# A four-stage graph network on one core: attention and last stage in one block, GpSimd and row statistics reordered

## Chip, cores, metric

The kernel runs on 1 core of one Trainium2 chip. The metric is the time on the device in microseconds, the median of the runs.

## What is computed

x has shape (64, 128, 128): 64 batches b, 128 nodes n, 128 features d. Four stages follow one another, each as x = layernorm(x + stage(x)), with adj a 128 x 128 matrix shared by all batches.

```
x = layernorm(x + L0(x, adj))   # two graph convolutions, then LSTMs over windows of 1 to 4 nodes
x = layernorm(x + L1(x, adj))   # A_hat x, W1, batch norm, relu, W2, batch norm
x = layernorm(x + L2(x, adj))   # graph attention over 256 edges, 4 heads:
    Xq = x @ W_lin.T ; Xv = x @ W_val.T
    e  = sum(leaky_relu(Xq[src] + Xq[dst], 0.2) * a) + log(adj[src, dst] + 1e-8)
    attn = softmax of e over the edges that share src
    Y = (sum over edges of attn * Xv[dst]) @ W_out.T
x = layernorm(x + L3(x, adj))   # M = adj * adj:
    h = relu(M (x W1)) ; h = relu(M (h W2)) ; M (h W3)     # 128 -> 256 -> 512 -> 128
```

## The kernel before

All of x lies in SBUF (`X`), in 16 groups (`NG`) of 4 batches (`GB`), 512 columns a group. Each stage is a software pipeline of slots: in slot i, an engine works on group i - k for the step that is k slots behind. `live(i, k)` says whether there is such a group. The order of an engine's work in a slot is the order of the code in its `slot` function; the engines run by themselves and meet at semaphores. A wait holds everything behind it on its engine. Products that need accuracy are made from a high part (`take_hi`, ScalarE, L123) and a low part (`take_lo`, VectorE, L130), as three passes in `mm3` (L109 to L111).

The attention stage is `l2`. Its first half, slots 0 to about 22 (the slots i), works group by group: ScalarE scales pre2 to `z` (L1165), TensorE transposes it back (L1105), VectorE adds it to X, takes the statistics and aggregates them (L1252, L1244, L980), GpSimd makes the root (`root_rows`, L988 and L990, a power) and normalises X in two operations of 512 columns (L1047, L1050), TensorE transposes X (L1090), ScalarE and VectorE take xt's parts, TensorE multiplies by the query and value weights (the QV product, L109 to L111, into one pair of PSUM banks that V and q are then read from), ScalarE and VectorE take V's and q's parts, TensorE sums q over each edge's ends (L1082), ScalarE applies the leaky ReLU (L1171), TensorE scores (L1126). In slots 14 to 18 and again 22 to 26 (`SOFT`), the softmax of one half of the groups is made: a scan for the maximum on VectorE (L1209, L1212), a subtraction on GpSimd (L1064), the exponential on ScalarE (L1183), two scans and a reciprocal on VectorE (L1217 to L1223), a product on GpSimd (L1068), a transpose on TensorE (L1151). In each slot GpSimd has these behind its normalisation or root of the slot.

The second half, j = i - 19, takes V by edge (L1119, L1120), weighs it (L1236), sums it per node (L1143) into `y` (L1188), multiplies by W_out (L117), adds it to X (L1273), and takes the statistics. The normalised X is written by ScalarE, four operations of 128 columns a group (L1193) with a bias `below` that VectorE makes (L1286).

The last stage is `l3`, a block of its own: it starts when all engines have ended `l2`. Its order is one list:

```
ORDER = [(0, 0), (3, 0), LAST, (3, 1), (1, 0), (1, 1), (3, 2), (3, 3), (2, 0), (2, 1), NEXT, (4, 0)]
```

(s, k) is part k of product s: 0 makes ax = M X (L117), 1 multiplies by W1, 2 by M again (L1354), 3 by W2, 4 by W3 (L1364), LAST by M. ScalarE's relu is at L1408. VectorE adds the result to X and takes statistics (`add_and_count`, L740, L744); GpSimd makes mean and scale from them in nine operations of 4 columns (`group_stats`, L752 to L761, L1451, L1453); NEXT is the normalisation on VectorE (L1424), one slot later, into `res`, which one DMA of 256 KB per group stores.

Of the kernel before, what the change touches and what calls it, by code (L numbers as in the profile page):

```python
# [16 lines left out]

# [119 lines left out]
def build(nc, x, xt, adj, gnn_w, lstm_w, whole_w, late_w, vecs, bg0, bg1, src, dst, out):  # L137
    with ExitStack() as ctx:
# [44 lines left out]
        with nc.sbuf_tensor("pre2", [128, B, T], F32, side="right") as m.pre2:  # L183
            with pre1:
                l1_second(nc, m)
            l2(nc, m)
        l3(nc, m, out)


# [803 lines left out]
def l2(nc, m):  # L993


    with ExitStack() as ctx:
# [3 lines left out]
        def sem(name):  # L1000
# [26 lines left out]
        made, scaled, back, added, counted, gathered, guarded, ready, centred, normed = [sem(f"d_{n}") for n in (  # L1027
            "made", "scaled", "back", "added", "counted", "gathered", "guarded", "ready", "centred", "normed")]
# [8 lines left out]
        SLOTS = FIRST + NG + 4  # L1037
        SOFT = (NG // 2 + 6, NG + 6)

        with nc.Block() as block:  # L1040
            @block.gpsimd
            def _(pool):
                def normalise(g):
                    x2 = X[:, g, :].rearrange("p (b d) -> p b d", b=GB)
                    mean, rstd = [mv[:, g * GB:(g + 1) * GB, k].unsqueeze(2).broadcast_to([128, GB, D]) for k in range(2)]
                    root_rows(nc, pool, mv, power, g, gathered, guarded, ready)
                    nc.gpsimd.tensor_tensor(x2, x2, mean, ALU.subtract).then_inc(centred, 1)  # L1047
                    pool.wait_ge(centred, g + 1)
# [5 lines left out]
                for i in range(SLOTS):  # L1054
                    j = i - FIRST
                    if live(i, 1):
                        normalise(i - 1)
                    if live(j, 2):
                        root_rows(nc, pool, m.mv, power, j - 2, gathered2, guarded2, ready2)
                    for k in range(2):  # L1060
# [4 lines left out]
                        if i == SOFT[k] + 4:  # L1065

                            pool.wait_ge(shared, 2 * k + 2)
                            nc.gpsimd.tensor_tensor(se[:, k, :], se[:, k, :], top[:, :], ALU.mult).then_inc(shared, 1)  # L1068

            @block.tensor  # L1070
            def _(pe):
                def slot(i, parity):
# [12 lines left out]
                    if live(i, 3):  # L1085
                        pe.wait_ge(normed, i - 2)
# [59 lines left out]
                    for k in range(2):  # L1146
                        if i == SOFT[k] + 4:
# [5 lines left out]
                            last.then_inc(attn_t, 1)  # L1153
                for i in range(SLOTS):
# [3 lines left out]
            def _(act):  # L1158
                def slot(i, parity):
                    u = (parity + 1) % 2  # L1160
                    j = i - FIRST
                    if live(i, 0):
# [3 lines left out]
                                             scale=m.bn2[:, 0:1]).then_inc(scaled, 1)  # L1166
                    if live(i, 6):
# [21 lines left out]
                    if live(j, 4):  # L1189
# [5 lines left out]
                        last.then_inc(m.normed, 1)  # L1195
                for i in range(SLOTS):
# [3 lines left out]
            def _(v):  # L1200
# [46 lines left out]
                def slot(i, parity):  # L1247
                    u = (parity + 1) % 2
                    j = i - FIRST
                    if live(i, 1):  # L1250
# [41 lines left out]
def l3(nc, m, out):  # L1292

    with ExitStack() as ctx:
        def sb(name, shape, dt=F32):
# [207 lines left out]
```

## Time and profile before

| | before |
|---|---|
| median of 3 runs | 865.84 us (864.63 to 866.37) |
| profiled execution | 865.93 us, its span 863.8 us |
| busy, share of the span | TensorE 766.4 us (89%), VectorE 539.2 (62%), ScalarE 447.7 (52%), GpSimd 237.7 (28%) |
| mean granted TensorE clock | 0.959 of full |
| stores of the result | 16 of 256 KB, 2.3 us to landing (median) |

A busy share is an average over stages with different limits. The times of the rows below are microseconds from the span's start; PE is TensorE, DVE VectorE, ACT ScalarE, POOL GpSimd. PEclk is the granted clock of TensorE as a share of 2.4 GHz. What stands in brackets at the end of a row is the idle time of the engine just before and what ended it. Attention lies at 461 to 621 us, the last stage behind it.

### The profile page before, as it was taken

How to read it: one execution, taken by the hardware profiler on the slowest of the kernel's cores; microseconds unless marked ns; L12 is line 12 of the kernel's file. 1: busy time of each engine (PE TensorE's matmuls, PEld its weight loads, DVE VectorE, ACT ScalarE, POOL GpSimd, SP SyncE). 2: the span in 40 equal slices, each digit the busy share in tenths (PEclk: the TensorE clock that was granted, in tenths of full speed). 3: DMA queues.
4: the chain of work that ended last, by engine and by line, in shares of the span. 5: the costliest groups of instructions: out<-in, count | busy, mean ns of one | idle time of the engine just before them, and what ended most of it. 6: DMA issues, size and time to landing. Idle time of an engine off the chain costs nothing. (4 is left out here: it accounts for less than half of the span.)

```text
span 863.8 us, 12631 instructions
## 1 busy us (share of the span) xinstructions
PE 766.4 (89%) x4589; PEld 645.2 (75%) x4589; DVE 539.2 (62%) x1304; ACT 447.7 (52%) x784; POOL 237.7 (28%) x459
## 2 busy tenths in 40 slices
PE   2999988999999998588695899979699999999994
PEld 2899766889998887455233777879589999999893
DVE  4466697777777677699586778678422434333333
ACT  1233886666666565355583677245544344443431
POOL 1023363221110010766004676133202121211212
PEclk9999999999999999699896999989899999999998
DMA  4321700000000000000000000000000000000001
GB/s 153 98 74 38 223 0 1 1 0 2 1 1 1 0 1 1 0 1 1 1 0 1 1 1 2 1 1 2 1 1 1 25 14 25 13 25 19 19 25 38
DMA packets 14653, 17.54 MB, mean 20 GB/s; under 512 B 1152, under 2 KB 10112, under 8 KB 14464
## 3 DMA queue, kind: packets, MB, share of 16 engines
q1 hardware_dynamic: 14592, 16.74, 6.4%
q8 instruction: 37, 0.61, 0.3%
q14 instruction: 24, 0.20, 0.1%
HBM read 12.54 MB, written 4.19 MB: 19 GB/s over the span
## 5 line engine op out<-in xcount | busy, mean ns | idle before, releaser
L686 ACT ACTIVATE gates<-ps,lbias 128x512 f32<-128x512 f32 (+1 forms) x252 | 146.1, 638 | 19.5 <-PE ps L111 13.6
L628 POOL TENSOR_TENSOR H<-hf,H 128x512 fp32r<-128x512 f32 (+1 forms) x36 | 55.3, 1537 | 205.2 <-DVE H L706 205.2
L109 PE MATMUL ps<-H,lstm 128*128 128x512 f32 (+1 forms) x252 | 94.8, 376 | 7.5 <-ACT gates L686 5.3
L111 PE MATMUL ps<-H,lstm 128*128 128x512 f32 (+1 forms) x252 | 93.8, 372 | 0.0
L1408 ACT ACTIVATE f_h<-ps 128x512 f32<-128x512 f32 x96 | 57.5, 599 | 69.7 <-PE ps L111 66.2
L110 PE MATMUL ps<-H,lstm 128*128 128x512 f32 (+1 forms) x252 | 93.5, 371 | 0.0
L699 DVE TENSOR_TENSOR hf<-gates,tanc 128x512 f32<-128x512 f32 (+1 forms) x72 | 59.9, 832 | 38.8 <-ACT tanc L675 31.1
L130 DVE TENSOR_TENSOR f_a<-ps,f_a 128x512 fp32r<-128x512 f32 x32 | 22.1, 692 | 94.7 <-ACT f_a L123 94.7
L675 ACT ACTIVATE tanc<-cell 128x512 f32<-128x512 f32 (+1 forms) x72 | 42.1, 585 | 59.0 <-DVE cell L732 55.6
L109 PEld LDWEIGHTS ps<-H,lstm 128*128 128x128 f32 x252 | 48.2, 191 | 18.9 <-ACT gates L686 6.5
L1364 PE MATMUL ps<-whole,f_h 128*128 128x128 f32 x512 | 59.9, 275 | 0.7 <-ACT f_h L1408 0.7
L1364 PEld LDWEIGHTS ps<-whole,f_h 128*128 128x128 f32 x512 | 58.4, 192 | 1.1 <-ACT f_h L1408 1.1
L109 PE MATMUL ps<-hs,lstm 128*128 128x512 f32 (+1 forms) x144 | 52.1, 362 | 2.3 <-DVE hs L709 2.3
L111 PEld LDWEIGHTS ps<-H,lstm 128*128 128x128 f32 x252 | 48.0, 191 | 7.7
L110 PEld LDWEIGHTS ps<-H,lstm 128*128 128x128 f32 x252 | 48.3, 192 | 7.2
L752 POOL TENSOR_TENSOR f_ln<-f_stats 128x4 f32<-128x4 f32 x16 | 3.5, 216 | 181.5 <-DVE f_stats L744 181.5
L109 PE MATMUL ps<-f_a,late 128*128 128x512 f32 x128 | 52.1, 407 | 0.5 <-DVE f_a L130 0.5
L111 PE MATMUL ps<-hs,lstm 128*128 128x512 f32 (+1 forms) x144 | 51.6, 358 | 0.0
L110 PE MATMUL ps<-hs,lstm 128*128 128x512 f32 (+1 forms) x144 | 51.5, 357 | 0.0
L111 PE MATMUL ps<-f_a,late 128*128 128x512 f32 x128 | 50.7, 396 | 0.0
L110 PE MATMUL ps<-f_a,late 128*128 128x512 f32 x128 | 50.6, 395 | 0.0
L970 PE MATMUL ps<-c_hid,whole 128*128 128x512 f32 x64 | 30.8, 644 | 7.2 <-ACT c_hid L940 7.2
(228 smaller groups left out, 1868.6 us busy)
## 6 DMA issues: line engine op xcount, KB each, us to landing
xt<-in_xt SPq DMA_DIRECT2D x16, 256.0 KB, 2.7
out<-f_res SPq DMA_DIRECT2D x16, 256.0 KB, 2.3
lraw<-in_lstm_w SPq DMA_DIRECT2D x1, 2048.0 KB, 9.3
late_raw<-in_late_w SPq DMA_DIRECT2D x1, 768.0 KB, 4.3
whole<-in_whole_w SPq DMA_DIRECT2D x1, 576.0 KB, 4.2
gnn<-in_gnn_w SPq DMA_DIRECT2D x1, 192.0 KB, 2.3
row_i<-in_src SPq DMA_DIRECT2D x1, 128.0 KB, 3.5
row_i<-in_dst SPq DMA_DIRECT2D x1, 128.0 KB, 3.7
```

The source lines that it names most:

```text
L109: nc.tensor.matmul(out, wh, xh, start=start, stop=False)
L110: nc.tensor.matmul(out, wh, xl, start=False, stop=False)
L111: return nc.tensor.matmul(out, wl, xh, start=False, stop=stop)
L130: return nc.vector.tensor_tensor(out, psum, f32(hi), ALU.subtract)
L628: nc.gpsimd.tensor_tensor(lo_, cols(c, hf[:, c.q, 0:c.n]), f32(hi_), ALU.subtract).then_inc(H_done, 1)
L675: nc.scalar.activation(tanc[:, c.q, 0:c.n], cell[:, c.q, 0:c.n], ACT.Tanh).then_inc(tanh_done, 1)
L686: nc.scalar.activation(gates[:, c.q, g, 0:c.n], ps[:, 4 * c.q + g, 0:c.n], ACT.Tanh if g == 2 else ACT.Sigmoid, bias=m.lbias[:, col:col + ...
L699: nc.vector.tensor_tensor(hf[:, q, 0:c.n], gates[:, q, 3, 0:c.n], tanc[:, q, 0:c.n], ALU.mult).then_inc(h_raw, 1)
L752: nc.gpsimd.tensor_tensor(mean_, S[:, g, :, 1], S[:, g, :, 4], ALU.add)
L970: last = nc.tensor.matmul(ps[:, q, :], whole(m, "L1W2", t), hid[:, q, t, :], start=t == 0, stop=t == 1)
L1364: last = nc.tensor.matmul(ob, h2[:, t, c], whole(m, "L3W3", t), start=t == 0, stop=t == 3)
L1408: nc.scalar.activation(BUF[s][:, k, :], ps[:, BANK[s][k], :], ACT.Relu).then_inc(hi[s], 1)
```

## The change

Five things are changed.

1. `l2` and `l3` become one block, `l2_l3`. `l3` now returns the parts of its slots for each engine, and slot i of the block runs slot i - 37 of the last stage from i = 37 (`L3`) on. In a slot TensorE, ScalarE and GpSimd have the last stage's work behind attention's, VectorE has it ahead. All steps of the last stage are one slot earlier in its own count, and the second part of product 3 waits once for attention's last read of its bank. The large buffers of the last stage lie where `pre2` was (`over_pre2`).
2. The two GpSimd operations of each softmax half stand first in their slot.
3. Groups 0, 2 and 4 (`ON_ACT`) are normalised, between the second stage and attention, by four ScalarE operations in place of two of GpSimd. VectorE makes their bias at the end of slot g + 1, ScalarE normalises in slot g + 2 behind `z`.
4. In the last stage the row statistics are aggregated by VectorE (`gather_rows`, four operations), and GpSimd makes only the root (`root_rows`, two operations in place of nine).
5. A group's result is stored as two DMAs of 128 KB, the first after two of the four column blocks.

```diff
             def _(pool):
                 def normalise(g):
...
                     root_rows(nc, pool, mv, power, g, gathered, guarded, ready)
+                    if g in ON_ACT:
+                        return
                     nc.gpsimd.tensor_tensor(x2, x2, mean, ALU.subtract).then_inc(centred, 1)
-                    pool.wait_ge(centred, g + 1)
+                    pool.wait_ge(centred, g + 1 - len([n for n in ON_ACT if n < g]))
...
                 for i in range(SLOTS):
                     j = i - FIRST
+                    for k in range(2):
+                        if i == SOFT[k] + 1:
+
+                            pool.wait_ge(soft, 5 * k + 3)
+                            nc.gpsimd.tensor_tensor(se[:, k, :], se[:, k, :], top[:, :], ALU.subtract).then_inc(lowered, 1)
+                        if i == SOFT[k] + 4:
+
+                            pool.wait_ge(shared, 3 * k + 2)
+                            nc.gpsimd.tensor_tensor(se[:, k, :], se[:, k, :], top[:, :], ALU.mult).then_inc(shared, 1)
                     if live(i, 1):
                         normalise(i - 1)
                     if live(j, 2):
                         root_rows(nc, pool, m.mv, power, j - 2, gathered2, guarded2, ready2)
...
+                    if i >= L3:
+                        l3_gpsimd(pool, i - L3)
...
             def _(act):
...
+                    if i - 2 in ON_ACT:
+                        g = i - 2
+                        act.wait_ge(lowered_a, ON_ACT.index(g) + 1)
+                        for b, x in enumerate(group4(X[:, g, :])):
+                            n = g * GB + b
+                            last = nc.scalar.activation(x, x, ACT.Identity, bias=below[:, n:n + 1], scale=mv[:, n, 1:2])
+                        last.then_inc(normed_a, 1)
                     if live(i, 6):
                         act.wait_ge(summed, i - 5)
...
                 def slot(i, parity):
                     u = (parity + 1) % 2
                     j = i - FIRST
+                    if i >= L3:
+                        l3_vector(v, i - L3)
                     if live(i, 1):
                         v.wait_ge(back, i)
...
                     if live(i, 4):
                         take_lo(nc, q[:, parity, LO, :, :], qvp[:, :, Q_, :], q[:, parity, HI, :, :]).then_inc(qvlo, 1)
+                    if i - 1 in ON_ACT:
+                        c = slice((i - 1) * GB, i * GB)
+                        v.wait_ge(ready, i)
+                        nc.vector.scalar_tensor_tensor(out=below[:, c], in0=mv[:, c, 0], scalar=-1.0, in1=mv[:, c, 1],
+                                                       op0=ALU.mult, op1=ALU.mult).then_inc(lowered_a, 1)
...
+    BEHIND = (0, 0, 0, 1, 1)
...
+            elif what == LAST:
+                if live(i, 2):
+                    v.wait_ge(last_prod, i - 1)
+                    add_and_count(nc, v, X, ps[:, LAST_BANK, :], stats, i - 2, added, counted)
+                    gather_rows(nc, v, mv, stats, i - 2, counted, gathered)
...
+    def sync(sp):
+        for g in range(NG):
+            for k in range(2):
+                sp.wait_ge(written, 2 * g + k + 1)
+                half = slice(k * GB // 2, (k + 1) * GB // 2)
+                sp.dma_start(outd[:, g, half, :], res[:, g % 2, :].rearrange("p (b d) -> p b d", b=GB)[:, half, :]
+                             ).then_inc(stored[g % 2], 16)
```

How the instructions stand, first on ScalarE from the start of the attention stage (`d_z` is z, `d_xt`, `V` and `d_q` the high parts, `d_lz` the leaky ReLU). Before:

```order
L1165 ACTIVATE d_z<-pre,bn 128x512 x4
L123 ACTIVATE d_xt<-ps 128x512
L1165 ACTIVATE d_z<-pre,bn 128x512
L123 ACTIVATE d_xt<-ps 128x512
L123 ACTIVATE V<-ps 128x512
L123 ACTIVATE d_q<-ps 128x512
L1165 ACTIVATE d_z<-pre,bn 128x512
L123 ACTIVATE d_xt<-ps 128x512
L123 ACTIVATE V<-ps 128x512
L123 ACTIVATE d_q<-ps 128x512
L1165 ACTIVATE d_z<-pre,bn 128x512
L1171 ACTIVATE d_lz<-ps 128x1024
```

The same place of the change, from slot 4 to the leaky ReLU of slot 6:

```order
L1182 ACTIVATE d_z<-pre,bn 128x512
L1189 ACTIVATE X<-X,e_below,d_mv 128x128 x4
L124 ACTIVATE d_xt<-ps 128x512
L124 ACTIVATE V<-ps 128x512
L124 ACTIVATE d_q<-ps 128x512
L1182 ACTIVATE d_z<-pre,bn 128x512
L124 ACTIVATE d_xt<-ps 128x512
L124 ACTIVATE V<-ps 128x512
L124 ACTIVATE d_q<-ps 128x512
L1182 ACTIVATE d_z<-pre,bn 128x512
L1189 ACTIVATE X<-X,e_below,d_mv 128x128 x4
L1195 ACTIVATE d_lz<-ps 128x1024
```

In slots 4 and 6 the normalisation of X (groups 2 and 4) now stands ahead of the high parts and of the leaky ReLU. Next, GpSimd in slots 15 and 16, around the first half of the softmax (`se` is the score, `s_top` the maximum). Before:

```order
L988 TENSOR_SCALAR d_mv<-d_mv 128x4
L990 TENSOR_TENSOR d_mv<-d_mv,d_power 128x4
L1047 TENSOR_TENSOR X<-X,d_mv 128x512
L1050 TENSOR_TENSOR X<-X,d_mv 128x512
L1064 TENSOR_TENSOR se<-se,s_top 128x256
L988 TENSOR_SCALAR d_mv<-d_mv 128x4
```

The same place of the change:

```order
L1071 TENSOR_TENSOR se<-se,s_top 128x256
L988 TENSOR_SCALAR d_mv<-d_mv 128x4
L990 TENSOR_TENSOR d_mv<-d_mv,d_power 128x4
L1058 TENSOR_TENSOR X<-X,d_mv 128x512
L1061 TENSOR_TENSOR X<-X,d_mv 128x512
L988 TENSOR_SCALAR d_mv<-d_mv 128x4
```

The subtraction stood behind the normalisation of group 14 and now stands ahead of it. Last, VectorE where the stages join (`e_below` is the bias, `f_ax` and `f_a_5228` low parts of the last stage). Before:

```order
L980 BN_AGGR mv<-e_stats 128x2 x4
L1286 SCALAR_TENSOR_TENSOR e_below<-mv 128x4 x2
L1040 UNCONDITIONAL_BRANCH
L1413 UNCONDITIONAL_BRANCH
L130 TENSOR_TENSOR f_ax<-ps,f_ax 128x512
L130 TENSOR_TENSOR f_a<-ps,f_a 128x512 x2
L130 TENSOR_TENSOR f_ax<-ps,f_ax 128x512
```

The change:

```order
L980 BN_AGGR mv<-e_stats 128x2 x4
L1319 SCALAR_TENSOR_TENSOR e_below<-mv 128x4
L131 TENSOR_TENSOR f_ax<-ps,f_ax 128x512
L131 TENSOR_TENSOR f_a_5228<-ps,f_a_5228 128x512 x2
L1319 SCALAR_TENSOR_TENSOR e_below<-mv 128x4
L131 TENSOR_TENSOR f_ax<-ps,f_ax 128x512
```

The bias of group 15 now comes behind the low parts of the last stage's first slot.

## Rows read from the trace of the kernel before

**Rows 1.** Windows: span, length, busy us of PE, PEld, DVE, ACT, POOL, PEclk, DMA:

```profile
483.00:540.00 57.00, 52.63 (x444) 42.50 (x444) 46.78 (x143) 40.76 (x63) 40.70 (x49) 1.00 0.00 1
640.00:850.00 210.00, 209.30 (x1417) 190.16 (x1417) 78.63 (x190) 88.03 (x148) 38.68 (x135) 1.00 0.07 18
```

**Rows 2.** Timeline, attention's first slots: start, length, engine, line, [idle before <- releaser]:

```profile
472.91 1.04 POOL L990 TENSOR_TENSOR d_mv<-d_mv,d_power 128x4 f32<-128x4 f32 x1
...
478.83 0.36 PE L109 MATMUL ps<-late,d_xt 128*128 128x256 f32 x1 [1.15 <-DVE d_q L130]
...
483.03 1.04 POOL L990 TENSOR_TENSOR d_mv<-d_mv,d_power 128x4 f32<-128x4 f32 x1
...
483.35 0.36 PE L109 MATMUL ps<-late,d_xt 128*128 128x256 f32 x1 [0.95 <-DVE d_q L130]
...
486.17 0.69 DVE L130 TENSOR_TENSOR V<-ps,V 128x512 fp32r<-128x512 f32 x1 [0.95 <-ACT d_q L123]
...
487.87 0.36 PE L109 MATMUL ps<-late,d_xt 128*128 128x256 f32 x1 [0.27 <-DVE d_q L130]
```

**Rows 3.** Timeline, slots 25 to 29, second half of the softmax:

```profile
573.54 1.03 POOL L990 TENSOR_TENSOR mv<-mv,d_power 128x4 f32<-128x4 f32 x1
...
577.59 0.73 POOL L1068 TENSOR_TENSOR se<-se,s_top 128x256 f32<-128x256 f32 x1
...
578.37 0.69 PE L1151 MATMUL ps<-ident,se 128*128 128x128 f32 x2 [4.59 <-POOL se L1068]
...
584.77 0.48 PE L1119 MATMUL ps<-V,dstn 128*128 128x512 f32 x1
...
588.40 0.48 PE L1119 MATMUL ps<-V,dstn 128*128 128x512 f32 x1
```

**Rows 4.** Timeline, from the attention stage to the last stage:

```profile
614.76 1.16 PE L117 MATMUL ps<-whole,e_y 128*128 128x128 f32 x8 [0.69 <-ACT e_y L1188]
...
618.05 3.22 ACT L1193 ACTIVATE X<-X,e_below,mv 128x128 f32<-128x128 f32 x8 [0.27 <-DVE e_below L1286]
...
623.66 0.60 ACT L123 ACTIVATE f_ax<-ps 128x512 fp32r<-128x512 f32 x1 [2.39 <-PE ps L117]
...
625.04 0.58 PE L109 MATMUL ps<-late,f_ax 128*128 128x256 f32 x1 [1.41 <-DVE f_ax L130]
```

**Rows 5.** Timeline, slots 15 to 17, first half of the softmax:

```profile
527.93 0.23 POOL L988 TENSOR_SCALAR d_mv<-d_mv 128x4 f32<-128x4 f32 x1 [1.02 <-DVE d_mv L980]
...
528.33 0.68 DVE L1212 TENSOR_TENSOR_SCAN s_top<-pen,s_run 128x256 f32<-128x256 f32 x1
...
530.38 1.04 POOL L1050 TENSOR_TENSOR X<-X,d_mv 128x512 f32<-128x512 f32 x1
...
531.78 0.60 PE L1090 MATMUL ps<-ident,X 128*128 128x128 f32 x4
...
533.08 0.36 PE L109 MATMUL ps<-late,d_xt 128*128 128x256 f32 x1 [0.71 <-DVE d_q L130]
```

**Rows 6.** Windows at the softmax wait and behind the last stage's start, columns as in rows 1:

```profile
575.00:577.00 2.00, 0.00 (x0) 0.00 (x0) 1.19 (x9) 0.95 (x3) 0.65 (x2) 1.00 0.00 0
...
581.00:583.00 2.00, 2.00 (x11) 2.00 (x11) 0.49 (x1) 0.00 (x0) 0.00 (x0) 0.50 0.00 0
...
629.00:631.00 2.00, 2.00 (x21) 2.00 (x20) 0.53 (x1) 0.86 (x2) 0.00 (x0) 1.00 0.00 0
```

**Rows 7.** Timeline, a first turn of the row statistics, and the tail:

```profile
649.59 0.21 POOL L752 TENSOR_TENSOR f_ln<-f_stats 128x4 f32<-128x4 f32 x1 [27.95 <-DVE f_stats L744]
...
855.03 0.87 DVE L744 BATCH_NORM_STATS2 f_stats<-X 128x6 f32<-128x128 f32 x4
...
855.83 1.14 DVE L1424 TENSOR_SCALAR f_res<-X,f_ln 128x128 f32<-128x128 f32 x4
...
856.18 0.29 POOL L752 TENSOR_TENSOR f_ln<-f_stats 128x4 f32<-128x4 f32 x1 [7.42 <-DVE f_stats L744]
...
859.91 1.12 DVE L1424 TENSOR_SCALAR f_res<-X,f_ln 128x128 f32<-128x128 f32 x4 [2.95 <-POOL f_ln L1453]
```

More of the change, by code:

```diff
@@ L18 @@
+import math
 from contextlib import ExitStack
@@ L185, in build @@
                 l1_second(nc, m)
-            l2(nc, m)
-        l3(nc, m, out)
+            l2_l3(nc, m, out)
 def setup(nc, m, xt, adj, gnn_w, lstm_w, vecs, bg0, bg1, src, dst):
@@ L990, in root_rows, with l2_l3 @@
     nc.gpsimd.tensor_tensor(var, var, power[:, :], ALU.pow).then_inc(ready, 1)
-def l2(nc, m):
+def l2_l3(nc, m, out):
     with ExitStack() as ctx:
@@ L1025, in l2 @@
         SUM_BANK, OUT_BANK = 6, 5
-        made, scaled, back, added, counted, gathered, guarded, ready, centred, normed = [sem(f"d_{n}") for n in (
-            "made", "scaled", "back", "added", "counted", "gathered", "guarded", "ready", "centred", "normed")]
+        made, scaled, back, added, counted, gathered, guarded, ready, centred, normed, lowered_a, normed_a = [
+            sem(f"d_{n}") for n in ("made", "scaled", "back", "added", "counted", "gathered", "guarded", "ready", "centred",
+                                    "normed", "lowered_a", "normed_a")]
         turned, thi, tlo, qv, qvhi, qvlo, summed, leaked, scored = [sem(f"d_{n}") for n in (
@@ L1036, in l2, with _ @@
         FIRST = NG + 3
-        SLOTS = FIRST + NG + 4
         SOFT = (NG // 2 + 6, NG + 6)
+        l3_tensor, l3_scalar, l3_vector, l3_gpsimd, l3_sync, L3_DEPTH = l3(nc, m, ctx, out, added2)
+        L3 = FIRST + NG + 2
+        SLOTS = L3 + NG + L3_DEPTH
+        ON_ACT = (0, 2, 4)
         with nc.Block() as block:
+            @block.sync
+            def _(sp):
+                l3_sync(sp)
             @block.gpsimd
@@ L1055, in _ @@
                     j = i - FIRST
[L1056 to L1059, printed above, removed]
                     for k in range(2):
@@ L1065, in _ @@
                         if i == SOFT[k] + 4:
-                            pool.wait_ge(shared, 2 * k + 2)
+                            pool.wait_ge(shared, 3 * k + 2)
                             nc.gpsimd.tensor_tensor(se[:, k, :], se[:, k, :], top[:, :], ALU.mult).then_inc(shared, 1)
+                    if live(i, 1):
+                        normalise(i - 1)
+                    if live(j, 2):
+                        root_rows(nc, pool, m.mv, power, j - 2, gathered2, guarded2, ready2)
+                    if i >= L3:
+                        l3_gpsimd(pool, i - L3)
             @block.tensor
@@ L1085, in slot @@
                     if live(i, 3):
-                        pe.wait_ge(normed, i - 2)
+                        on_act = len([n for n in ON_ACT if n <= i - 3])
+                        wait(pe, normed, i - 2 - on_act)
+                        wait(pe, normed_a, on_act)
                         wait(pe, tlo, i - 3)
@@ L1195, in slot @@
                         last.then_inc(m.normed, 1)
+                    if i >= L3:
+                        l3_scalar(act, i - L3)
                 for i in range(SLOTS):
```

265 lines of the change are left out of this document (119 added, 146 removed).

## The prediction

> **What bounds the kernel now.** I went from the busy time by slices to windows, then to the timeline, since this change touches four places that have different limits. In most of the last stage TensorE is busy without a break at full clock [rows 1]; work of other engines there is free, and what counts is when that stretch starts and how long the tail behind it is. In the first half of the attention stage one turn takes 4.52 us (483.35 to 487.87) [rows 2] and is a ring: the QV product on TensorE, the two high parts on ScalarE, V's low part at 486.17 and then q's on VectorE, and 1.70 us after the former the next QV product, which waited for VectorE. The ring has no slack, so a delay put into it is not won back. In the second half TensorE runs a turn of 3.63 us (584.77 to 588.40) and has one hole of 4.59 us, in which it waits for GpSimd's softmax product [rows 3]. Between the stages the last output product of attention ends at 615.92, and the first large product of the last stage (ax by W1) starts at 625.04 [rows 4]; in these 9.1 us TensorE has only the short product that makes ax. The sum below is made against the profiled execution, 865.93 us (span 863.80 and 2.13 around it); the median of the runs, 865.84, is the same within 0.1. About 0.2%, 1.7 us, is what a measurement of this kernel can tell from no change.
>
> **Start of the attention stage: groups 0, 2 and 4 on ScalarE.** GpSimd loses two 512-column operations for each; ScalarE gets four 128-column ones, 1.61 us a group (3.22 for eight) [rows 4]. But VectorE has to make the bias, and stands in its queue until GpSimd's power is there. ScalarE too waits in its queue, with everything behind it: leaky ReLU, xt's, V's and q's high parts. Group 2: the power ended at 473.95 [rows 2] and comes at about the same time, since GpSimd reaches it as late as before (group 1 waits for VectorE, which was held in slot 1). ScalarE is then busy until 475.7; xt hi (0.60), xt lo (0.69) and the statistics (0.87) follow, with 0.1 of overlap each, and V lo starts at about 477.6; 1.70 later, 479.3, is the QV product, which was at 478.83: +0.5. Group 4: the power ended at 484.07, now 484.6; with the bias ScalarE normalises from 484.8 to 486.4. The leaky ReLU (1.0) begins behind that, at 486.35; xt hi ends at 487.9, xt lo and the statistics at 489.3, V lo starts there in place of 486.17, and QV at 491.0 in place of 487.87: **+3.1** in all, the 0.5 included. From there the ring keeps its 4.52. Group 0 has no ring behind it yet and I cost it at nothing: what it wins (1.6 for 2.1) VectorE's wait takes back. Below, the bound is -0.5 (that win alone); above, three times 1.61, +4.8. I take the worked-out value, since each wait in it is in the order of the queues.
>
> **Softmax, first half (slot 15).** The subtraction stood behind group 14's normalisation and now stands ahead. It waits for VectorE's scan (528.33 + 0.68 = 529.01), while group 14's chain started at 527.93 [rows 5]. Then 0.73 for itself, so that the chain starts at 529.8 and, 3.49 long (527.93 to 531.42), ends at 533.3. TensorE turned this group at 531.78; the transposes (0.60) now put QV at 533.9 in place of 533.08: **+0.8**, once, ahead of the ring's next turn and of the reciprocal. Bounds: 0 if the ring has slack that I don't see, +1.9 if all that GpSimd is late (1.14 + 0.73) goes through. ScalarE's exponential gains nothing, as it had its table load in front of it. The product of this half has nothing beside it on GpSimd.
>
> **Softmax, second half (slots 23 to 26).** The product was held behind group 5's power, which waits for VectorE's next statistics. Now it goes first, when group 4's power ends (573.54 + 1.03 = 574.57). The product takes 0.73, so TensorE gets it at 575.4 in place of 578.37: **-3.0** [rows 3]. In the old run the clock was still full in the window 575 to 577 and was at 0.50 in 581 to 583 [rows 6]; the old stretch from 578.37 to 584.77 took 6.40 us, where an ordinary turn (3.63) and the softmax transposes (0.3, half of the 0.69 that they took at half clock) make 3.9. Back at work at 575.4, TensorE finds its full clock, 2.4 GHz, not 1.2: **-2.5** more. Bounds of the two: -3.0 (the clock falls all the same) and -5.8 (with the 0.3 that TensorE waited after the late exponential).
>
> **One block.** TensorE's first product of the last stage follows at once on the output product (614.76 + 1.16) [rows 4]. But ScalarE takes ax only after group 14's normalisation, in the middle of the pair that starts at 618.05: 618.05 + 1.61 = 619.7, in place of 623.66. So the next product starts at 621.0 in place of 625.04: -4.0. VectorE has the last stage's operations ahead of the bias of group 15, so group 15's 1.61 on ScalarE comes later, in slot 1 of that stage, ahead of ax of group 1; of it about 0.15 shows, as TensorE has the twelve passes of the third product's first two parts there to cover it. If that cover were gone it would be 1.6. And the clock: TensorE idles 4 us before 621.0, and behind such a wait it ran at half (0.58 for the first product of 256 columns, 0.36 at full) [rows 2, 4]. Before, it was back at full by the sixteen narrow products, most of the window 629 to 631 [rows 6]; now these come 4 us earlier after the restart and may run at half, which can cost from nothing to their length of about 1.9 again. I take +1.2. Sum **-2.7**, bounds -4.0 and -1.0. Pre2's place being reused costs nothing: it had been read long before.
>
> **Aggregation and halves.** In all turns but the last they are covered: 4 aggregations (the same kind of work as in attention) on a VectorE that is busy 79 of 210 us, and GpSimd gets shorter [rows 1]. In the tail, statistics end at 855.90 and VectorE got its scale after nine small GpSimd operations, at 859.91 [rows 7]. Now 0.4 for the aggregations on VectorE, a gap, and then 0.23 and 1.04 with gaps on GpSimd (1.35 in all): ready at 857.8, -2.1. In this time VectorE normalises group 14 out of SBUF (855.83, 1.14 us). Beside it a GpSimd addition took 0.29 instead of some 0.21 and started 0.1 late [rows 7]; I take +0.2 for the power. If GpSimd could do nothing until VectorE is through with group 14 (now 856.2 to 857.35, behind the aggregations), the scale would be ready at 857.35 + 1.35 = 858.7 and the tail win 1.2; the 0.29 speaks for far less. The Trainium skill ("SBUF — State Buffer", section "SBUF: two separate sides") says that VectorE and GpSimd have one port pair in common, and whoever holds it in a two-port operation shuts the other out for the whole of it; by this rule the tail wins 1.2, not 2.0. The halves: VectorE's last two column blocks end as before, the store behind them is half as big; the first half lands under it. 0 to -0.3, I take -0.1. SyncE issues 16 more DMAs, and waits for VectorE nearly all the time. Sum **-2.0**, bounds -2.4 and -1.0.
>
> **The sum.** 3.1 + 0.8 - 5.5 - 2.7 - 2.0 = -6.3: 865.93 - 6.3 = 859.6 us.
>
> **Rivals.** (a) The clock falls in the shorter wait of the softmax too: +2.5, 862.1. For it, where the level falls varies; against it, the window 575 to 577 shows 1.00. (b) ScalarE's normalisation costs the start nothing, or wins 0.5: 856.2. For it, GpSimd is relieved of 2 us a group; against it, the ring did not wait for GpSimd but for VectorE. (c) In the tail VectorE's normalisation of group 14 keeps GpSimd from group 15's scale until it ends: 858.7 in place of 858.0, +0.7, 860.3. For it, the one slower addition; against it, that it was slower by 0.1 and not by the 0.8 that was left of VectorE's work [rows 7]. It is what the skill's rule of the shared port pair gives here. (d) The change does not do what it says where the blocks join: ScalarE's normalisations or a reused buffer hold the last stage up to its old start, and 2.7 are lost: 862.3. (e) Slower than before: the holes of about 1.4 us that slots 5 to 7 get on TensorE keep the clock at half, or send it back there, for the whole ring. The QV product has twelve parts of 256 columns; at 1.2 in place of 2.4 GHz each takes 0.107 us more, 1.3 a turn, and all of that is in the ring. Over ten turns it is 13 us, 872.6; it decides against the kernel from six or seven such turns on (6.3 + 1.7 us). Against it, the level was full from 483 to 540 [rows 1], where TensorE waited a little in each turn too.
>
> **How the numbers follow.** My sum has 0.60; (a) 0.13; (b) 0.10; (c) 0.07; (d) 0.06; (e) 0.04. The rivals (a) to (d) all end under 864.1, so faster by over 0.2% has 0.91 with some of the sum's own spread taken off; within 0.2% gets 0.05, slower 0.04. The range goes from 856.8, which leaves out most of (b), to 863.0, which takes in (a), (c) and (d) and leaves out (e).
>
> **What would show it.** At the start, ScalarE's leaky ReLU some 4 us later, behind four normalisations, and turns of 4.52 after it: if QV of group 3 comes earlier than 490, my first term is wrong. Near 533, TensorE waiting for GpSimd about 1 us. In the second softmax half a hole of some 1.6 us at full clock in place of 4.59. Between the stages a product directly behind the output product, then 4 us of hole, then a half-clock stretch. In the tail, one 0.23 and one 1.04 operation on GpSimd. A time over 864 would mean that a hole at the start costs clock.

## The result, and the profile after

The changed kernel takes **859.71 us** (median of 4 runs, 858.54 to 859.86), the kernel before on the same chip 866.11 (4 runs, 864.63 to 867.42): ratio 0.9924, 95% interval 0.9905 to 0.9942. The forecast was 859.6 with a range of 856.8 to 863.0. The profiled execution took 859.65, with a span of 857.9 against 863.8 before: 5.9 less.

The total hit hides that two terms missed and made up for each other, so the span is cut at places that both kernels have. z is the first ScalarE operation of attention (the batch norm's z), QV3 the first QV product of group 3, at1 and at2 the transposes of the two softmax halves on TensorE, take9 the first product of the turn after at2's, W1 and W1b the first products by W1 of the last stage's groups 0 and 1, M15 the start of the last products by M (LAST of group 15). The forecast for W1-W1b is the +1.2 of the clock and the +0.15 of group 15's normalisation. Each column is the time from one place to the next, in us; "again" is the changed kernel run once more in the experiments.

| | to z | z-QV3 | QV3-at1 | at1-at2 | at2-take9 | take9-W1 | W1-W1b | W1b-M15 | M15-end | span |
|---|---|---|---|---|---|---|---|---|---|---|
| before | 461.08 | 26.79 | 52.65 | 37.85 | 6.40 | 40.27 | 9.98 | 218.29 | 10.49 | 863.8 |
| after | 462.24 | 29.69 | 53.35 | 35.04 | 3.79 | 36.20 | 11.97 | 217.70 | 7.92 | 857.9 |
| difference | +1.16 | +2.90 | +0.70 | -2.81 | -2.61 | -4.07 | +1.99 | -0.59 | -2.57 | -5.9 |
| forecast | 0 | +3.1 | +0.8 | -3.0 | -2.5 | -4.0 | +1.35 | 0 | -2.0 | -6.3 |
| again | 460.92 | 29.71 | 53.37 | 35.04 | 5.43 | 36.19 | 11.27 | 217.79 | 7.88 | 857.6 |

The 1.16 ahead of z lie before anything that the change touches, and are not there in the second run; over all the kernels below z starts anywhere from 460.1 to 462.0. Attention's start in the timeline of the changed kernel, which answers to [rows 2]:

```profile
474.88 0.17 DVE L1296 SCALAR_TENSOR_TENSOR e_below<-d_mv 128x4 f32<-128x4 f32 x1 [1.47 <-POOL d_mv L990]
...
475.08 1.65 ACT L1189 ACTIVATE X<-X,e_below,d_mv 128x128 f32<-128x128 f32 x4 [2.89 <-DVE e_below L1296]
...
484.53 1.04 POOL L990 TENSOR_TENSOR d_mv<-d_mv,d_power 128x4 f32<-128x4 f32 x1
...
485.60 0.16 DVE L1296 SCALAR_TENSOR_TENSOR e_below<-d_mv 128x4 f32<-128x4 f32 x1 [0.90 <-POOL d_mv L990]
...
485.80 1.65 ACT L1189 ACTIVATE X<-X,e_below,d_mv 128x128 f32<-128x128 f32 x4 [1.98 <-DVE e_below L1296]
...
487.35 1.00 ACT L1195 ACTIVATE d_lz<-ps 128x1024 f32<-128x1024 f32 x1
...
491.93 0.36 PE L110 MATMUL ps<-late,d_xt 128*128 128x256 f32 x1 [1.30 <-DVE d_q L131]
```

Read the brackets: VectorE stands 0.90 us for the power, ScalarE 1.98 for the bias, and only behind ScalarE's 1.65 come leaky ReLU (487.35) and the high parts that the ring needs. Next, the subtraction in the first softmax half, where [rows 5] had the chain of group 14 start at 527.93:

```profile
533.18 0.74 POOL L1071 TENSOR_TENSOR se<-se,s_top 128x256 f32<-128x256 f32 x1 [2.18 <-DVE s_top L1238]
533.89 0.23 POOL L988 TENSOR_SCALAR d_mv<-d_mv 128x4 f32<-128x4 f32 x1
...
536.34 1.04 POOL L1061 TENSOR_TENSOR X<-X,d_mv 128x512 f32<-128x512 f32 x1
...
537.20 0.72 DVE L1243 TENSOR_TENSOR_SCAN s_run<-same,se 128x256 f32<-128x256 f32 x1 [0.17 <-ACT se L1207]
537.35 0.60 POOL L988 TENSOR_SCALAR d_mv<-d_mv 128x4 f32<-128x4 f32 x1
537.43 0.66 PE L1105 MATMUL ps<-ident,X 128*128 128x128 f32 x4 [1.40 <-POOL X L1061]
```

GpSimd waited 2.18 us for the scan and TensorE then 1.40 for GpSimd. The second half, against [rows 3], with TensorE's hole at 2.08 in place of 4.59:

```profile
578.52 1.04 POOL L990 TENSOR_TENSOR mv<-mv,d_power 128x4 f32<-128x4 f32 x1
579.53 0.73 POOL L1075 TENSOR_TENSOR se<-se,s_top 128x256 f32<-128x256 f32 x1
...
580.32 0.44 PE L1166 MATMUL ps<-ident,se 128*128 128x128 f32 x2 [2.08 <-POOL se L1075]
```

Between the stages, against [rows 4], the timeline and then windows of it (length, busy us and count of PE, PEld, DVE, ACT and POOL, PEclk, DMA):

```profile
617.40 1.65 ACT L1217 ACTIVATE X<-X,e_below,mv 128x128 f32<-128x128 f32 x4 [0.28 <-DVE e_below L1319]
618.96 0.57 ACT L124 ACTIVATE f_ax<-ps 128x512 fp32r<-128x512 f32 x1
619.56 0.69 DVE L131 TENSOR_TENSOR f_ax<-ps,f_ax 128x512 fp32r<-128x512 f32 x1 [2.19 <-ACT f_ax L124]
620.31 0.58 PE L110 MATMUL ps<-late,f_ax 128*128 128x256 f32 x1 [4.14 <-DVE f_ax L131]
...
623.93 3.78 PE L1392 MATMUL ps<-adj,f_h 128*128 128x128 f32 x16 [0.69 <-ACT f_h L1439]
```

```profile
618.00:620.00 2.00, 0.00 (x0) 0.00 (x0) 0.44 (x1) 1.53 (x4) 0.81 (x2) 0.86 0.00 0
620.00:622.00 2.00, 1.69 (x8) 1.69 (x9) 0.25 (x1) 0.00 (x1) 0.00 (x0) 0.50 0.00 0
...
626.00:628.00 2.00, 2.00 (x11) 2.00 (x11) 0.69 (x1) 0.85 (x2) 0.00 (x0) 0.50 0.00 0
628.00:630.00 2.00, 2.00 (x10) 1.87 (x10) 0.76 (x2) 1.17 (x4) 0.00 (x0) 0.58 0.00 0
630.00:632.00 2.00, 2.00 (x10) 1.63 (x9) 0.66 (x1) 1.78 (x5) 0.00 (x0) 1.00 0.00 0
```

The pair's normalisation is cut after four operations by ax, and the first W1 product comes at 620.31. But the last stage begins 4 us earlier and the half clock does not end earlier: the level is back at full only late in the window 628 to 630 (before, the window 628 to 629 already has 0.85), so the sixteen narrow products, 3.78 us here, now run at 1.2 GHz. The tail, against [rows 7]:

```profile
852.61 0.38 DVE L980 BATCH_NORM_AGGREGATE f_mv<-f_stats 128x2 f32<-128x6 f32 x4
852.91 1.09 DVE L1453 TENSOR_SCALAR f_res<-X,f_mv 128x128 f32<-128x128 f32 x4
853.08 0.23 POOL L988 TENSOR_SCALAR f_mv<-f_mv 128x4 f32<-128x4 f32 x1 [9.77 <-DVE f_mv L980]
853.39 1.04 POOL L990 TENSOR_TENSOR f_mv<-f_mv,f_power 128x4 f32<-128x4 f32 x1
854.47 1.11 DVE L1453 TENSOR_SCALAR f_res<-X,f_mv 128x128 f32<-128x128 f32 x4 [0.47 <-POOL f_mv L990]
```

### The profile page after: what moved, and what is told of

It is laid out like the page before. It is cut to its first block and busy times, and to the rows that moved or that the text cites. A ratio compares the mean times of both kernels' runs of the same rounds, so it can differ in the third digit from the quotient of the medians.

```text
span 857.9 us, 12485 instructions
## 1 busy us (share of the span) xinstructions
PE 765.2 (89%) x4589; PEld 644.0 (75%) x4589; DVE 545.6 (64%) x1371; ACT 451.6 (53%) x796; POOL 210.4 (25%) x341
## 5 line engine op out<-in xcount | busy, mean ns | idle before, releaser
L988 POOL TENSOR_SCALAR f_mv<-f_mv 128x4 f32<-128x4 f32 x16 | 3.6, 227 | 214.1 <-DVE f_mv L980 214.1
```

## The experiments

Each kernel is the changed one with the edit shown, or, where it says so, the kernel before. Medians stand beside the ratio to the kernel before on the same chip. The experiments ran on three chips, on which the kernel before took 865.75, 865.96 and 865.90 us, so their medians can be set side by side. The segments are those of the table, from one profiled execution of each kernel. The questions were whether each term is due to the part of the change that I put it down to, and what the clock takes.

### No group on ScalarE at the start

```diff
-        ON_ACT = (0, 2, 4)
+        ON_ACT = ()
```

> The change with no group normalised on ScalarE (all on GpSimd, as before). My theory (ScalarE and VectorE stand in their queues behind GpSimd's power, +2.9 in the trace of the change): the QV product of group 3 starts 26.8 us after the stage's first ScalarE operation, as in the old kernel, and not 29.7; the time is 2.9 us below the change, about 856.8. Rival (the moved normalisation is free, and the 2.9 comes from the stage having started in another state of the clock): no difference to the change, 859.7. Second rival (ScalarE's work also helps, as GpSimd is short of time): slower than the change.

Measured: z-QV3 is 26.80, within 0.01 of before's 26.79; so all 2.9 us hang on this line. Median 855.37, 0.9881 (0.9864 to 0.9898), 4.3 under the change's 859.71. That is more than the segment: W1-W1b came out at 9.99 in place of 11.97, since the clock was back at full for the sixteen narrow products (2.05 us for them, not 3.78); more on this below. In this kernel the clock fell behind the softmax hole (at2-take9 5.41).

### Groups 0 and 2 only

```diff
-        ON_ACT = (0, 2, 4)
+        ON_ACT = (0, 2)
```

> Only groups 0 and 2 on ScalarE; group 4 stays on GpSimd. My theory: group 4 carries nearly all of the cost, since only there the leaky ReLU and the high parts of a running ring are behind it: 2.6 us below the change, 857.1, QV of group 3 about 27.1 after the stage's first ScalarE operation. Rival (each of the three groups costs the same, a third of 2.9): 1.0 us below, 858.7.

Measured: z-QV3 27.14. Group 4 alone carries 29.69 - 27.14 = 2.55 us, groups 0 and 2 together 27.14 - 26.80 = 0.34. The same four ScalarE operations so cost 2.55 us in one place and 0.17 a group in the two others; what costs is not ScalarE's work as such. That the ring is already running when group 4's wait comes fits this and the rows above, but was not tested by itself. Median 856.34, 0.9888 (0.9872 to 0.9903).

### Subtraction back behind the normalisation

The block for SOFT[k] + 1 goes behind the two calls that normalise; the product stays first.

```diff
-                        if i == SOFT[k] + 1:
-                            pool.wait_ge(soft, 5 * k + 3)
-                            nc.gpsimd.tensor_tensor(se[:, k, :], se[:, k, :], top[:, :], ALU.subtract).then_inc(lowered, 1)
...
                         root_rows(nc, pool, m.mv, power, j - 2, gathered2, guarded2, ready2)
+                    for k in range(2):
+                        if i == SOFT[k] + 1:
+                            pool.wait_ge(soft, 5 * k + 3)
+                            nc.gpsimd.tensor_tensor(se[:, k, :], se[:, k, :], top[:, :], ALU.subtract).then_inc(lowered, 1)
```

> The change with the softmax subtraction behind GpSimd's normalisation or root again, in both halves; the product stays first. My theory: TensorE no longer waits for group 14's normalisation (1.40 us in the change), -0.7; in the second half the exponential comes late again, +0.3, but the bias on VectorE is no longer stretched from 0.13 to 0.63 us beside the subtraction, -0.2; in all 0.6 below the change, 859.1. Rival (the early subtraction is what makes the second half quick): about 3 us slower than the change, 862.

Measured: QV3-at1 52.65, before's value; the 0.70 is the subtraction. In the second half it costs too: at1-at2 34.81 in place of 35.04, and this the prediction had not. Ahead of this run I had expected +0.1 here: +0.3 for an exponential that comes late again, which did not show, and -0.2 for VectorE's bias. The timeline of the changed kernel shows the bias:

```profile
568.64 0.72 POOL L1071 TENSOR_TENSOR se<-se,s_top 128x256 f32<-128x256 f32 x1 [1.87 <-DVE s_top L1238]
...
568.75 0.63 DVE L1319 SCALAR_TENSOR_TENSOR e_below<-mv 128x4 f32<-128x4 f32 x1
...
572.74 0.13 DVE L1319 SCALAR_TENSOR_TENSOR e_below<-mv 128x4 f32<-128x4 f32 x1
```

The same VectorE operation of four columns takes 0.13 us alone and 0.63 beside GpSimd's subtraction, and ends (569.38) as that ends (569.36). Counted from at1, VectorE's next operation starts 0.49 us later than with the subtraction back, and the reciprocal on the way to the product 0.20 later, which is about the 0.23. The other way round, GpSimd's 0.23 operation took 0.60 at 537.35 (in the fence above) while VectorE was in its scan. The Trainium skill ("SBUF — State Buffer", section "SBUF: two separate sides") says that a VectorE operation with two SBUF inputs and a GpSimd operation that reads SBUF share one port pair, which whoever starts first holds for its whole instruction; these two rows agree with it. Median 855.52, 0.9884 (0.9869 to 0.9899): 4.2 below the change, though the two segments give only 0.9; the rest is again in segments that the edit doesn't touch, W1-W1b (10.04) above all.

### Softmax product back behind the normalisation

The same move for the block of SOFT[k] + 4 (the wait on shared and the ALU.mult).

> The change with the softmax product behind the root of its slot again; the subtraction stays first. My theory: TensorE's hole before the softmax transposes is 4.6 to 5 us again and the clock falls to half in it, so the whole 5.4 us come back: 865.1. Rival (the gain of the second half comes from the early subtraction and exponential): not over 0.5 us from the change, 860. Second rival (the wait comes back, but the clock's part, 2.5, has another cause): 862.6.

Measured: at1-at2 38.04 and at2-take9 6.21, against 35.04 and 3.79 (or 5.43) with the change: wait and clock both return. Median 863.74, 0.9977 (0.9966 to 0.9988); moving this one operation is the largest single gain of the change, 4.0 us against the change's 859.71. I had expected all of 5.4; the clock's part of that is there in only some executions of the change, as the repeat below shows.

### The kernel before, with the softmax hole filled

Sixteen products into a bank that nobody reads stand in TensorE's queue ahead of the second half's transposes; nothing else changes. They keep TensorE at work and move nothing earlier.

```diff
+                            if k == 1:
+                                for _ in range(16):
+                                    nc.tensor.matmul(ps[:, 4, :], m.adj2s[:, HI, :], m.late[:, HI, 512:1024],
+                                                     start=True, stop=True)
```

> The kernel before, with sixteen products of 512 columns that nobody reads (into a free PSUM bank) in TensorE's hole ahead of the second softmax transposes; nothing waits for less. If 2.5 of the 5.4 us are the clock that falls in the hole, it stays at 1.00 through the stretch behind it, which takes 3.9 and not 6.40 us, and the time is 2.5 us below before, 863.6, though TensorE has more work. Rival (the slow stretch has another cause, such as VectorE's queue): no difference, 866.

Measured: at1-at2 unchanged at 37.84, at2-take9 **3.80 in place of 6.40**. TensorE still waited 0.93 us for GpSimd behind the filling:

```profile
573.38 3.91 PE L1151 MATMUL ps<-late,adj2s 128*128 128x512 f32 x16
...
578.21 0.44 PE L1155 MATMUL ps<-ident,se 128*128 128x128 f32 x2 [0.93 <-POOL se L1068]
```

So the turn behind the hole cost 2.6 us for the clock's sake alone. The median gained 1.6 (864.38, 0.9987, 0.9978 to 0.9996) and not 2.6: in the profiled execution W1-W1b rose from 9.98 to 11.92, in code that is the same as before.

### Statistics on VectorE, nothing else of the change

The kernel before with the last stage's aggregation as after (gather_rows on VectorE, root_rows on GpSimd, in place of group_stats and two GpSimd operations); one store a group, two blocks.

```diff
-                        group_stats(nc, pool, S, ln[:, q, :, :], g, halves, passed)
...
+                        root_rows(nc, pool, mv, power, i - 3, gathered, guarded, ready)
```

> The kernel before with only the row aggregation of the last stage on VectorE (GpSimd two operations for nine); one block per stage and whole stores as before. My theory: -2.1 us, all in the tail, 864.0; the turns of the last stage keep 14.00 us. Rival (the last stage's turns, 14.00 before and 13.96 in the change, get shorter by GpSimd's lighter load): 0.6 us more, 863.4, and turns of 13.96.

Measured: M15-end 8.33 in place of 10.49, -2.16; all other segments behind z are those of before within 0.03. Median 863.9, 0.9977 (0.9967 to 0.9986), which is -1.9 to -2.1 against the medians of before (865.84 to 865.96). It is the only term that was also run alone, on the kernel before.

### The hole between the stages filled

```diff
+            if (s, k, g) == (1, 0, 0):
+                for _ in range(FILL):
+                    nc.tensor.matmul(ps[:, 7, :], m.adj2s[:, HI, :], m.late[:, HI, 512:1024], start=True, stop=True)
```

with FILL = 16, into a bank not yet in use.

> The change with sixteen unread products of 512 columns (into a free PSUM bank) where TensorE waits 4.1 us for ax of the last stage. If the half clock behind this wait costs the 2.0 us that my sum had at 1.2, the clock stays at 1.00 and the time is 2.0 us below the change, 857.7; the sixteen take 3.8 us and just fit. Rival (they delay the first product instead, or the clock falls all the same): equal to the change or above, 859.7 to 860.5.

Measured: take9-W1 36.20 as before the edit, W1-W1b **8.81** in place of 11.97 (11.27 in the other run). The clock's price at the join is 2.5 to 3.2 us in these two executions of the change (and 1.2 where W1-W1b is 10.0). Median 856.51, 0.9889 (0.9875 to 0.9903): 2.9 below the repeat of the change (859.38).

### ScalarE takes ax ahead of the pair's normalisation

In ScalarE's slot, the call of l3_scalar moves to the front.

```diff
+                    if i >= L3:
+                        l3_scalar(act, i - L3)
...
-                    if i >= L3:
-                        l3_scalar(act, i - L3)
```

> The change with the last stage's work ahead of attention's on ScalarE too, as it is on VectorE. My theory: ax no longer waits for group 14's normalisation and its bias, so ScalarE takes it behind group 13's at 617.1 and not 618.96; the first product by W1 starts 1.8 us earlier, and the hole is 2.3 us; the time is 1.8 below the change, 857.9, and up to 2 more if the clock does not fall in the shorter hole, 855.9. Rival (group 14's and 15's normalisations, now later on ScalarE, hold up the last stage's high parts instead): equal to the change, 859.7.

Measured: take9-W1 34.27 (-1.93) and W1-W1b 8.75. The timeline shows a hole of 2.23 us in place of 4.14, with the clock still full behind it (0.39 for the first product, 2.05 for the sixteen):

```profile
616.50 0.57 ACT L124 ACTIVATE f_ax<-ps 128x512 fp32r<-128x512 f32 x1
...
617.85 0.39 PE L110 MATMUL ps<-late,f_ax 128*128 128x256 f32 x1 [2.23 <-DVE f_ax L131]
...
620.23 2.05 PE L1392 MATMUL ps<-adj,f_h 128*128 128x128 f32 x16 [0.69 <-ACT f_h L1439]
```

Median 854.21, 0.9869 (0.9856 to 0.9882): 5.2 us below the repeat of the change by moving two lines.

### The change once more, and the last stage two slots later

The changed kernel as it is, timed beside the others:

> The changed kernel as it is, measured beside the next ones. Two stretches took different lengths in the runs so far at the same code: the turn behind the softmax transposes (3.8 or 5.4 us, by whether the clock falls) and the last stage's first stretch behind ax (10.0 to 12.0 us). If they fall by chance in each execution, the median is anywhere from 857 to 860 and the single runs spread over 2 us or more. Rival (the time of the change is fixed at 859.7): 859.5 to 860.

Median 859.38, 0.9929 (0.9917 to 0.9941). Its segments are in the table: only the clock's differ. In this run the level fell behind the 2.09 us hole of the softmax, and 1.6 of the 2.6 that the first profile had won were not there. Windows of it:

```profile
577.00:579.00 2.00, 0.00 (x0) 0.00 (x0) 2.00 (x6) 2.00 (x5) 1.90 (x3) 1.00 0.00 0
579.00:581.00 2.00, 1.96 (x11) 1.79 (x12) 1.88 (x10) 0.12 (x1) 0.95 (x2) 0.84 0.00 0
581.00:583.00 2.00, 2.00 (x11) 2.00 (x11) 0.96 (x3) 0.00 (x0) 0.32 (x1) 0.50 0.00 0
```

The level was full through the hole (TensorE does nothing in the first window) and fell when TensorE was back at work (0.84). In the changed kernel's first profile the windows on either side of the same hole all have 1.00.

Then one number, meant to undo the overlap of the two stages:

```diff
-        L3 = FIRST + NG + 2
+        L3 = FIRST + NG + 4
```

> The change with the last stage beginning two slots later in the block, when attention has ended on every engine: the overlap alone is undone, the one block and its buffers stay. My theory: the first product by W1 starts 10.0 us after the last output product and not 6.2 (10.28 in the kernel before, with its block end of 0.3 us): 3.8 us above the change. The turns of the last stage stay at 13.96 us if it is the place of the buffers or the single block that made them 0.04 shorter; if the overlap did, they are 14.00. Rival (what counts is the block's end, not the overlap): within 0.5 us of the change.

Measured: take9-W1 37.78, not the old 40.27; median 860.23, 0.9941 (0.9928 to 0.9954), 0.85 over the change. My expectation was mistaken. A slot number doesn't hold an engine: TensorE, VectorE and GpSimd had little left in the two slots and went on to the last stage at once. Only ScalarE's queue came out in another order, with all eight operations of the pair ahead of ax (3.24 us in place of 1.65), which is the 1.59. So this kernel prices the order on ScalarE once more, and doesn't undo the block. With all eight ahead of ax, take9-W1 is still 2.49 under before's 40.27: that part of the -4.07 is not the order on ScalarE. It goes with the end of the block, for which TensorE's short product waited in the kernel before (its row there):

```profile
621.58 2.04 PE L117 MATMUL ps<-adj,X 128*128 128x128 f32 x8 [5.66 <-PEq L1040]
```

It does show that the shorter turns of the last stage (W1b-M15 217.69) don't hang on where the stages overlap.

### One store a group

The two stores of 128 KB are one of 256 again, with the counts of their semaphores.

```diff
-            for k in range(2):
-                sp.wait_ge(written, 2 * g + k + 1)
...
+            sp.wait_ge(written, g + 1)
+            sp.dma_start(outd[:, g, :, :], res[:, g % 2, :].rearrange("p (b d) -> p b d", b=GB)).then_inc(stored[g % 2], 16)
```

> The change with one store of 256 KB a group, behind all four column blocks. My theory: from the last product to the end 8.33 us, as in the kernel before with the aggregation alone, and not 7.92: 0.4 us above the change. Rival (the halves cost nothing and win nothing; the 0.4 has another source in the block): 7.9 us and no difference.

Measured: M15-end 8.32 in place of 7.92, so the halves win 0.4 in the tail. The list of DMA issues, first of the changed kernel and then of this one, has the median time from issue to landing last:

```profile
out<-f_res SPq DMA_DIRECT2D x32, 128.0 KB, 1.9
```

```profile
out<-f_res SPq DMA_DIRECT2D x16, 256.0 KB, 2.3
```

The median, 859.45, 0.993 (0.9917 to 0.9942), can't tell that from the change's 859.38.

### What the experiments point to

No group on ScalarE, the subtraction back, the product first, ax ahead of the pair's normalisation, and eight unread products in each of the two holes:

```diff
-        ON_ACT = (0, 2, 4)
+        ON_ACT = ()
...
+                                for _ in range(8):
+                                    nc.tensor.matmul(ps[:, 4, :], m.adj2s[:, HI, :], m.late[:, HI, 512:1024],
...
+    FILL = 8
```

> The parts that won, without those that lost: no group normalised on ScalarE, the softmax subtraction behind the normalisation again, the last stage's work first on ScalarE too, and eight unread products of 512 columns in each of TensorE's two holes (ahead of the second softmax transposes and ahead of the first product by W1) to keep the clock. By the stretches of the earlier runs: 26.80 + 52.65 + 34.8 + 3.8 + 34.3 + 8.8 + 217.7 + 7.9 = 386.8 us from the stage's start at some 461, a span of 847.8 and a time of 849.7. Rival (the losses and wins overlap, for instance the clock falls elsewhere): 852 to 855.

Measured: **849.26** (848.8 to 850.57), 0.9813 (0.9799 to 0.9827), 1.9% under the kernel before and 1.2% under the change. Its timeline at the two filled holes, TensorE alone:

```profile
573.23 2.10 PE L1167 MATMUL ps<-late,adj2s 128*128 128x512 f32 x8
575.03 0.27 PEld L1171 LDWEIGHTS ps<-ident,se 128*128 128x128 f32 x2
575.16 0.38 PE L1171 MATMUL ps<-ident,se 128*128 128x128 f32 x2
...
610.71 2.09 PE L1427 MATMUL ps<-late,adj2s 128*128 128x512 f32 x8
...
613.18 0.39 PE L110 MATMUL ps<-late,f_ax 128*128 128x256 f32 x1 [0.38 <-DVE f_ax L131]
```

The filling ends about when the awaited operand is there, and delays at most a little: at1-at2 is 34.95, where the subtraction back alone had 34.81. Both clock segments are the shortest of all these kernels: at2-take9 3.74, W1-W1b 8.74.

## Why the prediction came out, point by point

**Start, +3.1: +2.90.** Right in size and cause (26.80 without the groups). Step by step it was close: bias at 485.60 and ScalarE's start at 485.80, in an execution 1.16 late, against my 484.8. The split was right for group 4 (2.55 of my 2.6) and near for the other two (0.34 of my 0.5). Rival (b), that it costs nothing, is out.

**First softmax half, +0.8: +0.70.** Right, and undone by moving the subtraction alone.

**Second half, wait -3.0: -2.81.** The product's early place gave -3.04 (37.85 before, 34.81 with only the subtraction back), as forecast. What I left out is that the subtraction in front costs 0.23 in this half as well; the trace shows VectorE's bias held up beside it.

**Second half, clock -2.5: -2.61 in one execution, -0.97 in the other.** The step that failed is "Back at work at 575.4, TensorE finds its full clock". It can: 3.79 in the first profile. It doesn't always: with the product first and the hole not filled, the stretch took 5.41 to 5.43 in five profiled executions and 3.79 to 3.80 in four (the change, the subtraction back, the late last stage, the single store). The hole was 2.08 or 2.09 us in eight of them and 1.55 with the subtraction back. The changed kernel itself did both, so rival (a), for which I had 0.13, is a matter of the single execution more than of the kernel; over these nine the term is -1.7. The filled hole shows that the clock is behind it.

**One block: -4.07 for the start of the stage, as forecast (-4.0).** Of it 2.49 goes with the block's end that is gone, and 1.58 with the four normalisations ahead of ax in place of eight; with ax first another 1.93 went. Group 15's 1.66 us on ScalarE (at 629.17) made TensorE wait nowhere in the change's profile, where I had 0.15. Rival (d) is out. **The clock's +1.2 was mis-sized: +1.99 in the first profile, +1.3 in the second.** Of my "from nothing to their length of about 1.9 again" the first profile has the upper end: the sixteen narrow products took 3.78.

**Tail, -2.0: -2.57.** The aggregation gave -2.16 (forecast -2.1). The +0.2 for GpSimd's power beside VectorE's normalisation was 0: 1.04 us at 853.39, as alone. Rival (c) is out; the two-port lock that the Trainium skill names ("SBUF — State Buffer", section "SBUF: two separate sides") isn't seen between these two operations; whether VectorE's is a two-port one no run shows. The halves gave -0.4, not -0.1, and are what was mis-sized: I had them between 0 and -0.3, but half the bytes landed 0.4 us sooner (1.9 for 2.3). So the tail as a whole lies outside my bound of -2.4.

**Not forecast: W1b-M15, -0.5 to -0.6,** over some fifteen turns of the last stage, 0.04 each. It is in every kernel with the one block (217.69 to 217.81) and in none with two (218.29 to 218.30). It isn't the statistics (218.29 with them alone) nor the place of the overlap. The buffers' new places or the order within one block remain; I didn't tell them apart.

**Rival (e), half clock in the ring,** did not come: QV3-at1 is before's 52.65 once the subtraction is back.

**The sum.** Without the 1.16 ahead of the stage, the first profile has 7.1 less and the second 6.0 (857.6 - 863.8 = -6.2, of which -0.16 ahead of z); my 6.3 lies between. Larger gains than I had (tail 0.6, turns 0.5) met larger costs of the clock. That the total hit to 0.1 us is in part luck: these errors happened to cancel.

**What stays open.** Behind a hole of 4.14 us at the join (5.74 with the late last stage), W1-W1b was 11.3 to 12.0 in the change, its repeat, and the kernels with the product back, the late last stage and the single store, but 10.0 in the three without group 4 on ScalarE or with the subtraction back. Before's own code gave 9.98 and, with the softmax hole filled, 11.92. The level goes down about this hole in all of them; windows of 1 us show when it fell and came back. No group on ScalarE, then the repeat, then the first profile:

```profile
617.00:618.00 1.00, 0.85 (x4) 0.85 (x5) 0.10 (x1) 0.00 (x0) 0.00 (x0) 0.62 0.00 0
620.00:621.00 1.00, 0.31 (x3) 0.29 (x3) 0.00 (x0) 0.60 (x1) 0.00 (x0) 0.67 0.00 0
```

```profile
621.00:622.00 1.00, 1.00 (x8) 1.00 (x7) 0.00 (x0) 0.17 (x1) 0.00 (x0) 0.65 0.00 0
628.00:629.00 1.00, 0.82 (x7) 0.63 (x6) 0.76 (x2) 0.18 (x1) 0.00 (x0) 0.93 0.00 0
```

```profile
619.00:620.00 1.00, 0.00 (x0) 0.00 (x0) 0.44 (x1) 0.53 (x2) 0.00 (x0) 0.71 0.00 0
629.00:630.00 1.00, 1.00 (x5) 0.87 (x5) 0.13 (x2) 0.83 (x3) 0.00 (x0) 0.67 0.00 0
```

In the three with 10.0 the level fell within 0.1 us of the first W1 product and was back after some 3 us; with the product back and in the repeat it fell 0.3 and 0.6 us behind that product and was back after some 7; in the first profile, the late last stage and the single store it fell in the hole, 0.9 us or more ahead of the product, and was back after some 10. So in these kernels the length of the half clock goes with the moment at which it begins, though no run moved that moment alone, and in before's block the same sorting does not hold (it fell 7 to 8 us ahead and was back after 10 and, with the hole filled, 17). The chip does not decide: the product back (11.5) ran on the same chip as the three with 10.0, and two kernels with before's two blocks gave 10.0 and 11.9 on one chip. What sets the moment stays open. It is one reason why the medians of two single undos (-4.3 for the groups, -4.2 for the subtraction) come out so much larger than their segments (2.9 and 0.9): 1.9 to 2.0 lie in W1-W1b in the profiled executions. The segments price an edit; the medians price it together with a clock level that may tip.

## What to carry to other kernels

A wait that an in-order queue takes for a helper's sake costs by what is queued behind it, not by the work relieved: moving three normalisations off GpSimd, for which TensorE had waited only in the first two turns (1.85 and 1.49 us in the kernel before), cost 2.9 us, and moving one softmax product ahead of one such wait won 3.0 and the clock behind it. When a change shortens a hole on TensorE or pulls work towards one, price the clock behind it as a term of its own that may come out at either level; and if the operand can't come earlier, products that nobody reads, sized to end as it arrives, bought back 2.6 us in one hole and 2.5 to 3.2 in the other. Check a forecast that hit by segments: here gains of 0.5 and 0.6 that I had not counted paid for a clock that I had priced too low.

## What the runs showed of the hardware

- Behind a hole of 2.1 us TensorE's granted clock stayed full in some executions and fell in others, in the same code; where it fell, it did so with TensorE at work again (window 579 to 581 of the repeat, 0.84). Behind 2.23 us at the join it stayed full in the one run that had it; behind 4.14 us there it fell in each, in two of them (the repeat, the product back) only after the first W1 product, which still took 0.38 us.
- A product of 512 columns into a bank that nobody reads costs 0.24 to 0.26 us (3.91 for 16, 2.10 for 8), and 16 or 8 of them held the clock over both holes (at2-take9 3.80 and 3.74, W1-W1b 8.81 and 8.74).
- A four-column VectorE operation went from 0.13 to 0.63 us beside a GpSimd operation on SBUF, and a GpSimd one from 0.23 to 0.60 beside VectorE's scan; but GpSimd's power at 1.04 us wasn't stretched by four 128-column VectorE operations out of SBUF beside it.
- A store of 128 KB landed 1.9 us after its issue (median of 32), one of 256 KB 2.3 (median of 16).
